# Four gated cross-attention layers on one core: new order at the joints of the stages, and keys and values of the single-head layers made for two batches at a time

### Which function is being tuned?

```python
x = x + tanh(g_xattn[0]) * attention_1_head(layernorm(x), ctx, mask)         # L0
x = x + tanh(g_ffn[0])   * (top_256_tokens_of_8_experts(x') + shared_mlp(x')) # x' = layernorm(x)
x = x + tanh(g_xattn[1]) * attention_16_heads(layernorm(x), ctx, bias, mask)  # L1
x = x + tanh(g_ffn[1])   * real(ifft(fft(layernorm(x)) @ w))  + bias          # inside the gate
x = x + tanh(g_xattn[2]) * attention_16_heads(layernorm(x), ctx, mask)        # L2
x = x + tanh(g_ffn[2])   * ternary_mlp(layernorm(x))
x = x + tanh(g_xattn[3]) * attention_1_head(layernorm(x), ctx)                # L3
x = x + tanh(g_ffn[3])   * top_1_of_8_experts(layernorm(x))

# one single-head attention
scores = einsum('btd,bsd->bts', query, key_p) / sqrt(256)
outputs = einsum('bts,bsd->btd', softmax(scores), value)   # value = ctx @ Wv + bv
# the gate of an expert block
logits = einsum('gsd,de->gse', x, gate)                    # e = 8 experts
```

### What was edited?

In the single-head layers the keys and the values of two batches are made together, at every second step: the keys with one moving operand of 240 columns in one bank, the values side by side in another. ScalarE now also moves the values out of that bank; their bias is added to x on GpSimd instead (scaled by the attention gate), and VectorE's addition of it is gone. For the first six batches the gate's rows are normalized on ScalarE, with an offset that GpSimd computes, instead of on VectorE. The gate's logits are made transposed, with the gate (padded to 32 columns) as the stationary operand in four column groups and the rows as the moving one, and VectorE's 32x32 transpose takes them out. At the end of layer 0 part of the shared MLP comes earlier. In the stream fillers are put at steps 2 and 12 to 16, one attention half is moved forward at step 16, VectorE takes one maximum earlier, and at the ternary MLP's start the hidden tile 2 and the first weighing come earlier. NB is 8, UN is 16, KC and TB are 2, SK is 120, SQ and D are 256.

```diff
+LEFT = 6
...
         tg = sb("tg", [P, 8], F32)
-        gates = sb("gates", [P, 2, KC, E], F32)
+        gates = sb("gates", [P, 2, KC, 32], F32)
...
+        V4 = sb("V4", [P, 3 * D], F32)
+        nb2 = sb("nb2", [P, TB], F32)
+        logit32 = pick.rearrange("p h n -> p (h n)")[:, 0:2 * NT * 32].bitcast(F32).rearrange("p (t e) -> p t e", t=NT)
+        logit = logit32[:, :, 0:E]
...
         z2 = c.take(4 * D, "p (t n) -> p t n", t=4)
-        KT = c.take(2 * KC * SK, "p (u k n) -> p u k n", u=2, k=KC)
-        V1 = c.take(2 * D, "p (u n) -> p u n", u=2)
+        KT = c.take(2 * KC * SK + 2 * D)[:, 0:4 * KC * SK].rearrange("p (q k u n) -> p q k u n", q=2, k=KC, u=2)
+        V1 = V4.rearrange("p (u n) -> p u n", u=3)
...
                     g.wait_ge(q["var"], b0 + k + 1)
-                    g.tensor_tensor(rstd[:, 2 * a:2 * a + 2], ve[:, 2 * a:2 * a + 2], mhalf[:, 0:2], ALU.pow).then_inc(q["rstd"], 1)
+                    if q is gt and k >= 1:
+                        g.wait_ge(gt["z"], b0 + k)
+                    m = g.tensor_tensor(rstd[:, 2 * a:2 * a + 2], ve[:, 2 * a:2 * a + 2], mhalf[:, 0:2], ALU.pow)
+                    if q is gt and k < LEFT:
+                        g.drain()
+                        for t in range(TB):
+                            m = g.tensor_scalar(nb2[:, t:t + 1], mv[:, 2 + t, 0:1], rstd[:, 2 + t:3 + t], -1.0, ALU.mult, ALU.mult)
+                    m.then_inc(q["rstd"], 1)
+
+                def add_bias_row(k):
+                    r = rows[:, ROWS.index("v0" if L == 0 else "o3"), :]
+                    g.wait_ge(one["z"], b0 + k + 1)
+                    for t in range(2 * k, 2 * k + TB):
+                        m = g.tensor_tensor(x[:, t, :], x[:, t, :], r, ALU.add)
+                    m.then_inc(one["xo"], 1)
 
                 if L == 0:
                     rstd_of(one, 0, 0)
+                    g.wait_ge(load["values"], 32)
+                    g.wait_ge(su["tanh"], 1)
+                    r0 = rows[:, ROWS.index("v0"), :]
+                    g.tensor_scalar(r0, r0, tg[:, 0:1], None, ALU.mult)
+                    g.drain()
+                add_bias_row(0)
                 for s in range(NB + 1):
                     if s + 1 < NB:
                         rstd_of(one, s + 1, 0)
@@ -461,6 +487,8 @@
                             move(t)
                     if 1 <= s:
                         rstd_of(gt, s - 1, 1)
+                    if s + 1 < NB:
+                        add_bias_row(s + 1)
                 if L == 3:
...
+                    if s == UN + 1:
+                        g.wait_ge(load["ternary"], 48)
+                        weigh(0)
                     if s >= 3:
                         rstd_side(s - 3)
                     if s + 2 < UN:
                         add_output_bias(s + 2)
...
                 def keys_values(k):
 
                     if k >= 2:
-                        pe.wait_ge(q["V_sb"], b0 + k - 1)
-                    bank = psum[k % 2]
+                        pe.wait_ge(q["V_sb"], b0 + k)
                     for m_ in range(KC):
                         for c in range(KC):
-                            mm(bank[:, m_ * SK:(m_ + 1) * SK], W["q0"][:, c, m_ * P:(m_ + 1) * P],
-                               ctxT[:, c, k * SK:(k + 1) * SK], c == 0, c == KC - 1)
-                    for c in range(KC):
-                        m = mm(bank[0:SK, 256:512], ctxT[:, c, k * SK:(k + 1) * SK], W["v0"][:, c, :], c == 0, c == KC - 1)
-                    m.then_inc(q["K_ps"], 1)
+                            mm(psum[0][:, 2 * m_ * SK:2 * (m_ + 1) * SK], W["q0"][:, c, m_ * P:(m_ + 1) * P],
+                               ctxT[:, c, k * SK:(k + 2) * SK], c == 0, c == KC - 1)
+                    for b in range(2):
+                        for c in range(KC):
+                            m = mm(psum[1][0:SK, b * D:(b + 1) * D], ctxT[:, c, (k + b) * SK:(k + b + 1) * SK], W["v0"][:, c, :],
+                                   c == 0, c == KC - 1)
+                    m.then_inc(q["K_ps"], 2)
 
                 def turn_z(k):
                     pe.wait_ge(q["z"], b0 + k + 1)
@@ -802,7 +832,7 @@
                         mm(o, ones[0:3, :], bcast(browT[0:3, 0, k * SK:(k + 1) * SK], 1, TB), True, False)
                     for t in range(TB):
                         for c in range(KC):
...
+                    for c in range(KC):
+                        turned = zT_all[:, c, k * SQ:(k + 1) * SQ] if L == 0 else zT2[:, k % 2, c, :]
+                        quarter = turned.rearrange("p (t j i) -> p j t i", t=TB, i=32)
+                        for j in range(4):
+                            m = mm(psum[7][32 * j:32 * j + 32, 0:TB * 32].rearrange("p (t i) -> p t i", t=TB),
+                                   gates[:, L // 3, c, :], quarter[:, j], c == 0, c == KC - 1)
                     m.then_inc(gt["l_ps"], 1)
 
                 def group_ranks(n):
@@ -894,7 +926,7 @@
                             turn_z(s)
                         if 1 <= s <= NB:
                             turn_p(s - 1)
-                        if s + 1 < NB and not lead:
...
                             scores(s)
@@ -903,9 +935,19 @@
                         elif s == NB + 1:
                             late_rows(6, 7, 8)
                             group_ranks(2)
+                        early = L == 0 and s == 7
+                        if early:
+                            values(s - 1)
+                        if L == 0 and s == 7:
+                            pe.wait_ge(load["shared"], 32)
+                            pe.wait_ge(q["V_sb"], NB)
+                            shared_hidden(0, 0)
+                            turn_p(NB - 1)
                         if 2 <= s:
                             gate_turn(s - 2)
-                        if 1 <= s <= NB:
+                        if L == 0 and s == 7:
+                            values(NB - 1)
+                        elif 1 <= s <= NB and not early:
                             values(s - 1)
                         if L == 3 and s == 6:
                             group_ranks(0)
@@ -914,14 +956,11 @@
                         if 2 <= s:
                             logits(s - 2)
                     if L == 0:
-                        turn_p(NB - 1)
-                        values(NB - 1)
-                        pe.wait_ge(load["shared"], 32)
-                        shared_hidden(0, 0)
+                        pe.wait_ge(q["V_sb"], NB)
+                        shared_hidden(0, 1)
                         gate_turn(NB - 2)
-                        shared_hidden(0, 1)
+                        shared_hidden(0, 2)
                         logits(NB - 2)
-                        shared_hidden(0, 2)
                         gate_turn(NB - 1)
                         shared_hidden(0, 3)
                         logits(NB - 1)
@@ -1328,8 +1367,12 @@
...
+                    if s == 2:
+                        fill(psum[5], 8)
                     if now:
                         scores(s, 0)
+                    if s == UN:
+                        attend(s - 2, 1)
                     if old:
                         turn_max(s - 1)
                     if free and not late:
@@ -1338,7 +1381,7 @@
                         turn_z(s + 1)
                     if s == 1:
                         values(1)
-                    if past:
+                    if past and s != UN:
                         attend(s - 2, 1)
                     if new and (free or s == 0):
                         keys(s + 1)
@@ -1357,6 +1400,8 @@
                         queries(s + 1)
                     if s == UN + 1:
                         tern_hidden(1)
+                    if late or s == UN - 1:
+                        fill(psum[7], 8 if late else 16)
                     if now:
                         scores(s, 1)
                     if spectrum or s == 0:
@@ -1366,8 +1411,12 @@
                     if late:
                         side_turn(s - 4)
                         output(s - 2)
+                    if s == UN:
+                        fill(psum[7], 16)
                     if old:
                         attend(s - 1, 0)
+                        if s == UN - 1:
+                            fill(psum[7], 9)
                         turned_scores(s - 1, 1)
                     if past and not free:
                         output(s - 2)
@@ -1375,9 +1424,10 @@
                         values(s + 1)
                     if free and not late:
                         output(s - 2)
+                tern_hidden(2)
                 tern_turn(0)
                 for t in range(2, NT + 2):
-                    if t < NT:
+                    if 2 < t < NT:
                         tern_hidden(t)
                     if t - 1 < NT:
                         tern_turn(t - 1)
@@ -1386,7 +1436,6 @@
                     elif t == NT:
...
                 q = one
 
                 def take_k(k):
```

(81 more changed lines are left out.)

### Where does the old version spend its time?

The page is one execution under the profiler, slowest core; times in us unless marked ns, Lnnn a source line. Parts: engine busy times, 40 slices in busy tenths (PEclk is TensorE's granted clock), DMA queues, the critical chain, the costliest instruction groups (busy, mean ns, idle before and its releaser), DMA issues.

```text
span 862.1 us, 14986 instructions
## 1 busy us (share of the span) xinstructions
PE 818.1 (95%) x5678; PEld 630.4 (73%) x5678; DVE 475.8 (55%) x1269; ACT 308.5 (36%) x610; POOL 264.6 (31%) x352
## 2 busy tenths in 40 slices
PE   8999999999999998899999998888999988899996
PEld 7875676588888886567776765556778776788885
DVE  3784875400133327788888888758987865000000
ACT  3344112213231325454544544444554424122211
POOL 1212332022243322123235223017873225021212
PEclk9999999999999999999999999979999979799999
DMA  7134701045464456000000000000000113354541
GB/s 246 26 147 123 295 2 52 26 142 214 134 236 132 122 169 235 2 2 1 2 2 2 2 1 2 2 2 1 1 1 2 50 44 105 99 185 143 187 139 22
DMA packets 35201, 71.10 MB, mean 82 GB/s; under 512 B 10418, under 2 KB 25146, under 8 KB 30267
## 3 DMA queue, kind: packets, MB, share of 16 engines
q1 hardware_dynamic: 28265, 60.46, 19.7%
q0 software_dynamic: 6144, 8.31, 5.0%
q10 hardware_dynamic: 722, 1.39, 0.4%
HBM read 55.50 MB, written 14.80 MB: 82 GB/s over the span
## 4 chain that ended last, share of the span: by engine, by line
PE 80%; DVE 9%; issue 4%; ACT 3%; DVEq 2%; POOL 1%; another core or an unknown queue 1%; POOLq 0%; ACTq 0%
PE banks L690 74%; DVE small L2138 3%; ACT arena L1625 2%; PE banks L1303 1%; PE banks L837 1%; PE banks L1259 1%; PE banks L1054 1%; DVE arena L2187 1%; PE banks L1128 1%; PE banks L786 1%; ACT arena L1407 0%; DVE arena L1735 0%; DVE x L2169 0%; POOL arena L604 0%
## 5 line engine op out<-in xcount | busy, mean ns | idle before, releaser
L690 PE MATMUL banks<-arena 32*120 32x256 f32 (+6 forms) x1848 | 174.0, 384 | 10.9 <-DVE small L2138 4.0
L690 PEld LDWEIGHTS banks<-arena 32*120 32x120 f32 (+5 forms) x1848 | 108.6, 166 | 48.7 <-issue 22.3
L1407 ACT ACTIVATE arena<-banks 128x512 f32<-128x512 f32 (+3 forms) x151 | 79.6, 552 | 143.9 <-PE banks L1201 35.7
L690 PE MATMUL banks<-ffw,arena 128*128 128x256 f32 (+2 forms) x640 | 117.1, 338 | 0.2 <-DVE x L1713 0.2
L690 PE MATMUL banks<-arena,ew 128*128 128x256 f32 x512 | 115.1, 383 | 0.7 <-ACT arena L1407 0.7
L690 PE MATMUL banks<-ew,arena 128*128 128x256 f32 x512 | 113.3, 379 | 0.0
L690 PEld LDWEIGHTS banks<-arena,ew 128*128 128x128 f32 x512 | 98.5, 193 | 15.1 <-ACT arena L1407 1.4
L690 PEld LDWEIGHTS banks<-ew,arena 128*128 128x128 f32 x512 | 96.2, 190 | 12.5
L690 PEld LDWEIGHTS banks<-ffw,arena 128*128 128x128 f16 (+1 forms) x640 | 84.4, 135 | 24.7 <-issue 3.0
L2138 DVE TENSOR_REDUCE small<-banks 128x16 f32<-128x1920 f32 x32 | 69.0, 2156 | 23.0 <-PE banks L690 22.1
L1625 ACT ACTIVATE arena<-banks,mcol 120x2048 f32<-120x2048 f32 x32 | 63.1, 1973 | 45.3 <-PE banks L690 45.3
(11 more groups left out here) (255 smaller groups left out, 1266.0 us busy)
## 6 DMA issues: line engine op xcount, KB each, us to landing
ew<-in_w SPq DMA_DIRECT2D x32, 1024.0 KB
xrow<-arena SPq DMA_DIRECT2D x1, 2064.0 KB, 23.5
zrow<-arena SPq DMA_DIRECT2D x8, 256.0 KB, 2.2
ffw<-in_shared SPq DMA_DIRECT2D x2, 1024.0 KB, 6.6
acc<-x SPq DMA_DIRECT2D x4, 512.0 KB, 3.6
ffw<-in_tern SPq DMA_DIRECT2D x2, 1024.0 KB, 7.5
out<-x SPq DMA_DIRECT2D x8, 256.0 KB, 2.0
arena<-xrow SPq DMA_DIRECT2D x7, 258.0 KB, 4.1
```

Source lines behind the costliest of these rows:

```text
L690: return pe.matmul(o, l, r, start=a, stop=b)
L1407: return nc.scalar.activation(o, i_, ACT.Copy)
```

### How fast was the old version?

| what | value |
|---|---|
| median of the timed runs | 862.54 us |
| the profiled execution's own time | 864.07 us |
| span of the profiled execution | 862.1 us |
| TensorE (PE) busy | 818.1 us, 95% |
| TensorE weight loads (PEld), overlapping | 630.4 us, 73% |
| VectorE (DVE) busy | 475.8 us, 55% |
| ScalarE (ACT) busy | 308.5 us, 36% |
| GpSimd (POOL) busy | 264.6 us, 31% |
| mean granted TensorE clock | 0.979 |

### What was predicted before the run?

TensorE was taken to bound the kernel (818.1 of 862.1 us matmuls). Single-head layers 8 to 9 us net, stream's end 5, layer 3's tail 3, joint and head 1.5: 18 us off 862.5, predicted 844.5 us, range 833 to 856.

### Faster or slower?

Slower: a run takes 3.1% more time than it did.

The changed kernel takes 888.86 us (median of 10 runs, 882.71 to 894.65), the kernel before 861.41 us in the same comparison: a ratio of 1.031, with a 95% interval of 1.027 to 1.036. It is 3.1% slower, 27 us. The profiled execution of after took 886.21 us, with a span of 884.5 us; that of before 864.07 us, with 862.1 us. (One time of before, 1383.2 us, stands far off the other nine, 856.99 to 868.39 us; the ratio leaves it out.)

The account below looks back on a forecast made before the run.

Parts of the forecast that it names:

- Keys of two batches in one go save about 0.5 us per batch: Single-head layers: four key matmuls of 240 columns serve two batches, where eight of 120 took 1.05 us per batch.
- The gate's matmuls get 0.4 us cheaper per batch: Single-head layers: the eight gate matmuls load a quarter of the weights each and stream 64 columns, 0.4 us less.
- The longer gate chain through GpSimd and ScalarE costs perhaps 2 us: Single-head layers: making the gate's rows through GpSimd and ScalarE gives back perhaps 2 us of the 14 us gain.
- Every second step has a bare wait of 0.5 us: Single-head layers: nothing stands between the turn of z and the scores at every second step; about 3.5 us go back.
- Layer 3's wait of 1.92 us goes, since its rows move to ScalarE, and gives 3 us: Layer 3's tail: the clock falls after a wait for VectorE's normalization, which moves to ScalarE; about 3 us return.
- The stream's end returns 5 us: End of the two-layer stream: fillers, moved attention and the ternary block ahead of the turn return about 5 us.
- The ternary start: Start of the ternary MLP: a 2.12 us wait for GpSimd goes, counted within the about 5 us of the stream's end.
- The joint of layer 0 and the stream's head give about 1.5 us: Layer 0's joint with the shared expert and the head of the two-layer stream: together about 1.5 us less.
- The way to the other side: Layer 3: thinner TensorE work meets late ScalarE and GpSimd deliveries, more half clock; about 870 us, slower by over 2% 0.03.

### Why was the prediction wrong?

**The main cause of the 27.4 us is that keys and values are made for two batches at every second step.** With that alone undone the kernel took 871.85 us instead of 888.86: 17.0 us. The pair splits TensorE's even stream of a single-head layer into a light and a heavy step. In the light one it waits 2.04 us in layer 0 and 2.42 to 2.65 in layer 3 for the gate's rows, which come from the chain of the batch before and don't come sooner because TensorE has less to do; the heavy one has 7.52 us of its own work. Behind one of the two such waits in layer 0 and all three in layer 3 the clock falls to half, and two of layer 3's heavy steps meet it (9.75 and 9.94 us instead of 7.52). The pair also makes layer 0's first scores wait 1.61 us, since the keys and values of both batches are made ahead of them, and the clock falls there too. Mean clocks are 0.93 and 0.82 in the two layers, against 1.00 and 0.96 with one batch per step. The last part, that the clock and not the unevenness is most of it, is read from two traces (14.43 against 14.12 us for two steps at full clock, and 26.7 against 3.7 us at half clock); no run held the clock full with the pairs in place.

The Trainium skill, page "TensorE: Matmul & The Clock Gate", section "What's actually happening", has the clock gated at half by default and released by activity. The traces agree that the clock falls where TensorE waits (5.18 us busy of 8 in one stretch of layer 3, and a clock of 0.50 in the next), though not behind every such wait.

What else adds up: on top of one batch per step, ordering GpSimd's bias rows first and giving the gate's rows back to VectorE brought 6.0 us (865.85 us); leaving out the fillers of the stream's steps 12 to 14 brought 3 x 1.79 = 5.4 us by the trace (883.47 us with the pairs in place). 17.0 + 6.0 + 5.4 = 28.4 us, against 27.4 lost. All three undone in one kernel was not tried. With the first two undone the single-head layers were already shorter than before the change (42.31 and 43.93 us against 43.07 and 45.45).

Point by point:

- **Keys of two batches in one go save about 0.5 us per batch.** This is the step that failed first. It read "x8" of a group as eight matmuls. The program issues four key matmuls per batch; each one in float32 stands in the trace as two records. Four matmuls of 240 columns are again 8 records, and take 1.62 us for two batches against 2 x 0.89: 0.08 us saved per batch, a sixth of what was forecast. The term shrinks from about 8 us to 1.3 over 16 batches. The Trainium skill, page "FP8 and Floating Point Precision", section "TensorE Precision Notes", has a true FP32 product take four passes. By that page an estimate for 240 columns is 4 x 240 / 2.4 GHz = 0.40 us per matmul, and the trace has 1.62 / 4 = 0.41: it agrees, so streaming sets this price, and a moving operand twice as wide barely lowers it per column (0.41 us for 240 columns, 0.22 for 120).
- **The gate's matmuls get 0.4 us cheaper per batch.** Right, and a little low: 0.90 us from start to start became 0.36.
- **The longer gate chain through GpSimd and ScalarE costs perhaps 2 us.** Too little, and GpSimd's bias rows in the same chain were not priced. With the pairs in place the chain was hidden (1.4 us came back at most); with one batch per step its two parts gave back 6.0 us.
- **Every second step has a bare wait of 0.5 us.** That wait is there (0.51 us), but it is the smaller of two. The forecast priced only the turn of z that had nothing behind it. It didn't ask what becomes of TensorE's saved time in a step whose next input comes from a chain over VectorE, GpSimd and ScalarE: it turned into the wait of 2.04 us. So nothing was saved, and the step with the keys and values in it became the longer one.
- **Layer 3's wait of 1.92 us goes, since its rows move to ScalarE, and gives 3 us.** It grew to 2.42 us, now for ScalarE, behind GpSimd's offsets.
- **The stream's end returns 5 us.** The clock there rose as forecast, but 41 fillers took the place of the time. From step 14's output to the last one both kernels take the same, 38.70 us at 0.87 before and 38.65 us at 1.00 after. The fillers of steps 12 to 14 were not priced at all, and cost 5.4 us. The ternary start gave 0.9 us of the 2 read from its wait.
- **The joint of layer 0 and the stream's head give about 1.5 us.** The joint gave 1.4 (134.27 us became 132.90). The head lost more: from its start to its first output it went from 34.95 to 37.13 us. VectorE's earlier maximum pushes back the rows that TensorE turns next, which it then waits 2.12 us for, and 8 fillers stand at step 2. This was read from the two traces and not tested by a run.
- **The way to the other side** named the clock and the late deliveries, and put 20 us at half speed; the mean clocks of the two layers give 26.7 us (6.9 and 19.8), 4.5 before. It had the right mechanism, but sized the outcome at 870 us, and slower by over 2% had a chance of 0.03. That was far too small: the profile of before already showed a fall of the clock behind a single wait of 1.92 us.

### What carries over to other kernels?

Where a pipelined loop has two limits close together, here TensorE's work (6.1 us a step with one batch) and a chain over the other engines (7.06 us), taking work off the shorter one saves nothing. Bundling that work on every second turn leaves the light turns as long as the chain (6.91 us) and makes the heavy ones as long as TensorE's work (7.52 us): keep every turn equally full. A wait of TensorE that is new or longer can cost twice, once as itself and once as half clock in what comes behind it. Fillers have to be priced like other work: ahead of scores that another engine needs, eight of them cost their full length, 1.79 us, and 41 at the stream's end raised the clock from 0.87 to 1.00 and saved nothing.

### What did the runs show of the hardware?

- The float32 matmuls of the keys, values, gate and fillers are each recorded twice, so counts of a group must be checked against the program before a price per matmul is made of them.
- The changed kernel's time follows the granted clock from run to run: 880.9 us of span at a mean clock of 0.979 and 892.9 us at 0.964, with the same instructions. With one batch per step the clocks lay between 0.985 and 0.993 and the times within 4.6 us.
- In the five profiled kernels with the pairs TensorE waited 1.9 us or more for the gate's rows 25 times in the two single-head layers. 22 times the clock was down to half during the wait or within 2 us behind it, 3 times it stayed full. None of the 15 waits of 0.9 to 1.6 us for those rows, over all profiles, was followed by such a fall. In between it went both ways with one batch per step: a wait of 1.76 us had the fall, one of 2.37 us had not.
